# Two attention layers on one core: blocks of 8x16 pixels, two score matmuls, operands by DMA from DRAM scratch

**Profiler page.** How to read it: one execution, slowest core, us unless ns; L and a number is a source line. 1 busy time by engine, 2 the same in 40 slices (tenths; PEclk the granted TensorE clock), 3 DMA queues, 4 the chain that set the end, 5 groups by cost and what they waited for, 6 DMA issues and landing times.

```text
span 4502.5 us, 61513 instructions
## 1 busy us (share of the span) xinstructions
PE 4362.6 (97%) x21040; PEld 3598.8 (80%) x21040; DVE 3098.5 (69%) x2917; ACT 2475.1 (55%) x2624; POOL 1338.8 (30%) x511
## 2 busy tenths in 40 slices
PE   6999999999999999999999999999999999999999
PEld 5977789777897778877788777887778877788777
DVE  4488744887448874488754886558864588645886
ACT  2377633776327764377543775437754377443774
POOL 2233322333222332233322332223332233322332
PEclk9999999999999999999999999999999999999999
DMA  3010221002210022100221002110031100311003
GB/s 117 24 39 10 81 79 42 20 10 85 75 51 11 10 85 76 56 8 12 91 71 50 10 10 101 61 50 10 10 106 57 50 10 10 111 59 43 10 10 115
DMA packets 124724, 217.69 MB, mean 48 GB/s; under 512 B 21936, under 2 KB 97456, under 8 KB 124080
## 3 DMA queue, kind: packets, MB, share of 16 engines
q1 hardware_dynamic: 111968, 164.59, 11.7%
q10 hardware_dynamic: 12544, 50.33, 2.9%
HBM read 188.94 MB, written 54.26 MB: 54 GB/s over the span
## 4 chain that ended last, share of the span: by engine, by line
PE 85%; DVE 8%; issue 5%; ACT 1%; DVEq 0%; DMA 0%; SPq 0%; POOL 0%; ACTq 0%
PE ps L322 11%; PE ps L323 11%; PE ps L324 11%; PE ps L368 8%; PE ps L411 7%; PE ps L413 7%; PE ps L412 7%; PE ps L391 6%; PE ps L389 6%; PE ps L390 6%; PE ps L487 4%; DVE nmax L791 3%; DVE R L796 2%; DVE sumrow L815 1%; DVE R L819 1%
## 5 line engine op out<-in xcount | busy, mean ns | idle before, releaser
L796 DVE TENSOR_TENSOR R<-p,R 128x1024 fp32r<-128x1024 f32 x768 | 1136.5, 1481 | 98.7 <-ACT R L644 92.4
L791 DVE TENSOR_REDUCE nmax<-ps 128x1 f32<-128x1024 f32 x768 | 935.6, 1220 | 269.0 <-PE ps L368 260.2
L322 PE MATMUL ps<-R 128*128 128x512 f32 (+1 forms) x2880 | 1011.5, 351 | 28.6 <-DVE R L819 18.7
L644 ACT ACTIVATE R<-ps 128x1024 fp32r<-128x1024 f32 x768 | 788.9, 1027 | 423.3 <-PE ps L413 420.7
L323 PE MATMUL ps<-R 128*128 128x512 f32 (+1 forms) x2880 | 1002.6, 348 | 0.0
L324 PE MATMUL ps<-R 128*128 128x512 f32 (+1 forms) x2880 | 1002.3, 348 | 0.0
L641 ACT ACTIVATE p<-ps 128x1024 f32<-128x1024 f32 x768 | 787.7, 1026 | 238.6 <-PE ps L391 198.7
L411 PE MATMUL ps<-R 128*128 128x512 f32 x1536 | 617.5, 402 | 40.5 <-DVE R L796 40.3
L1032 POOL TENSOR_TENSOR R<-wraw,R 128x1536 fp32r<-128x1536 f32 x97 | 344.1, 3548 | 1022.1 <-ACT R L622 1020.1
L322 PEld LDWEIGHTS ps<-R 128*128 128x128 f32 x2880 | 547.4, 190 | 106.0 <-DVE R L819 22.1
L323 PEld LDWEIGHTS ps<-R 128*128 128x128 f32 x2880 | 547.9, 190 | 68.8
(11 more groups left out here) (69 smaller groups left out, 4544.8 us busy)
## 6 DMA issues: line engine op xcount, KB each, us to landing
wraw<-in_wqkv SPq DMA_DIRECT2D x74, 768.0 KB, 4.6
k<-recips_scratch SPq DMA_DIRECT2D x96, 256.0 KB, 3.8
q_odd<-state ACTq DMA_DIRECT2D x8, 3072.0 KB, 10.4
v<-state ACTq DMA_DIRECT2D x8, 3072.0 KB, 21.2
state<-v SPq DMA_DIRECT2D x48, 512.0 KB, 4.9
wraw<-in_wproj SPq DMA_DIRECT2D x24, 768.0 KB, 13.5
q_odd<-in_x SPq DMA_DIRECT2D x6, 512.0 KB, 6.7
rowb<-in_v_bias SPq DMA_DIRECT2D x8, 384.0 KB, 4.0
```

Source lines behind the costliest of these rows:

```text
L322: pe.matmul(out, a[0], b[0], start=first, stop=False)
L791: dve.tensor_reduce(nmax[:, e, j:j + 1], D(1) if first and j % 2 else D(2), AX_X, ALU.max, negate=True).then_inc(max_taken, 1)
L796: dve.tensor_tensor(Pl[u % 2], p32[:, u % 2, :], Ph[u % 2], ALU.subtract).then_inc(lo_ready, 1)
```

**Old kernel.**

| what | value |
|---|---|
| median of 3 runs | 4501.88 us (4501.3 to 4503.11) |
| the profiled execution, its own time | 4504.29 us |
| its span in the trace | 4502.5 us |
| granted TensorE clock | 0.998 |
| busy: PE / PEld / VectorE / ScalarE / GpSimd | 97% / 80% / 69% / 55% / 30% |
| chain that ended last: PE / VectorE / issue / ScalarE | 85% / 8% / 5% / 1% |
| DMA moved | 217.69 MB, mean 48 GB/s |

**Reference program.**

```python
# x: (4, 32, 32, 768); two layers, each with 12 heads of 64; S = 1024 tokens
def layer(x, Wqkv, bqkv, Wproj, bproj, rel_h, rel_w):
    q, k, v = split(groupnorm(x, 32) @ Wqkv + bqkv)        # layer 0 has no bqkv
    bias  = einsum('bhwc,hkc->bhwk', q, Rh)[..., :, None]  # Rh = rel_h[h - k + 31]
    bias += einsum('bhwc,wkc->bhwk', q, Rw)[..., None, :]
    attn  = softmax(64 ** -0.5 * q @ k.T + bias)
    return x + (attn @ v) @ Wproj + bproj                  # all in float32
```

**Modification.** Tokens are ordered in blocks of 8x16 pixels, so that a 128-token tile of keys spans 8 rows and 16 columns of the image. The bias and the row maximum then fit as further contraction rows of one matmul: `K1` x `ring` has 64 rows of q (high), 16 rows and 32 rows of bias (high and low) and one of the maximum, 113 in all; `K2` x `Q2` has 64 + 64 rows and adds (high k x low q) and (low k x high q). The splits of q, k and the bias are made in the projection stage, stored to DRAM scratch, and each head's operands are loaded from there. A ring of eight tiles holds the moving operand, one tile for each step. V is split once for all heads, with a column of ones behind each head's 64, which gives the row sums; the weight tiles of the value matmuls have 65 or 64 columns. GpSimd has no work in the attention stage but weight splits. The bias products are moved by one engine each, alternating, and the tables for them come ready from the host.

```diff
-    pe.matmul(out, K3[e][:, ks], Q3[e][:, qs], start=True, stop=False)
-    pe.matmul(out, Kh[e][:, ks], Ql[e][:, qs], start=False, stop=False)
-    last = pe.matmul(out, Kh[e][:, ks], Qh[e][:, qs], start=False, stop=True)
+    if part == 0:
+        pe.matmul(out, K1[e][0:KROWS, ks], ring[0:KROWS, u, qs], start=True, stop=False)
+    else:
+        last = pe.matmul(out, K2[e][:, ks], Q2[e][:, qs], start=False, stop=True)
...
+def load_max_ops(e, p):     # Qm: 64 rows of q, 2 x 32 of bias; Km: 64 rows of k
...
+def load_score_ops(e, p):
+    for dst, what, low in ((K1[e][0:HD, :], "k", 0), (K2[e][0:HD, :], "k", 0), (K2[e][HD:P, :], "k", 1),
+                           (Q2[e][0:HD, :], "q", 1), (Q2[e][HD:P, :], "q", 0)):
+        sp.dma_start(dst.bitcast(F32), split_rows(what, low, p, e * HD, HD)).then_inc(score_ops[e], 16)
+def load_ring(a, e, p):     # two tiles of the ring: 64 rows of q, 2 x 8 and 2 x 16 of bias
+    dst = ring.bitcast(F32)[:, 2 * a:2 * a + 2, :]
...
+def refill(a, e, p, n):
+    sp.wait_ge(sc_done, STEPS * n + 2 * a + 2 - STEPS)
+    sp.sem_inc(gate, 1)
+    load_ring(a, e, p)
+def load_rows(part):        # the row maxima, into row 112 of four tiles
+    dst = R[MAX_ROW:MAX_ROW + 1, part * 4 * S:(part + 1) * 4 * S].bitcast(F32)
+    sp.dma_start(dst, rowf[part * 32:(part + 1) * 32, :].bitcast(F32)).then_inc(rows_loaded[part], 16)
...
-ORDER = ["SSV2V", "SSV3V", "SS4VV", "S5SVV", "6SSVV7", "SSVRV", "VVSS0", "SSVV1"]
+ORDER = ["SSMABC"] * 4 + ["RSSABMC"] + ["SSMABC"] * 3
...
-def split_qk(e, pr, n, v_tiles=None):     # GpSimd, each head
-def split_v(e, pr, n):                    # GpSimd, each head
-def query_high(e, pr):                    # VectorE, each head
-def sum_half(e, g, s, half):              # VectorE, each head
-def key_high(e, pr):                      # ScalarE, each head
-def query_copy(e, pr):                    # ScalarE, each head
+def store_split(lb, what, m):             # SyncE, 18 times a pass, 2 x 512 KB
+def query_split(lb, m):                   # VectorE, projection stage
+def key_high(lb, m):                      # ScalarE, projection stage
+def key_low(lb, m):                       # VectorE, projection stage
+def bias_high(lb, m):                     # ScalarE, projection stage
+def bias_low(lb, m):                      # VectorE, projection stage
+def value_high(lb, d):                    # ScalarE, projection stage
+def value_low(lb, d):                     # VectorE, projection stage
+def max_all(e, n):
+    dve.tensor_copy(nmax_all[:, :, :], nmax[:, e:e + 1, :].to_broadcast([P, STEPS, STEPS])).then_inc(max_spread, 1)
+def row(n):
+    dve.tensor_copy(rowf[0:STEPS * STEPS, :], ps[0:STEPS * STEPS, 4, 0:P]).then_inc(row_ready, 1)
+def normalise_pair(lb, p):                # VectorE now, GpSimd before
+    dve.tensor_tensor(tile, tile, recip[:, :], ALU.mult).then_inc(an_ready, 1)
```

More of the change, by code:

```diff
@@ new lines, in two_layers, with wsplit @@
+        xh = [rtile(2 * k) for k in range(CT)]
+        xl = [rtile(2 * k + 1) for k in range(CT)]
+        ring = rtile(0, STEPS).rearrange("p (v s) -> p v s", v=STEPS)
+        Ph = [rtile(8), rtile(9)]
+        Pl = [rtile(10), rtile(11)]
+        Qm = [rtile(18), rtile(12)]
+        Km = [rtile(19), rtile(13)]
+        K1 = [rtile(20), rtile(15)]
+        K2 = [rtile(21), rtile(16)]
+        Q2 = [rtile(22), rtile(17)]
+        def wsplit(slot, low):
+            o = (12 if slot else 15) * S + low * CT * WC
+            return R[:, o:o + CT * WC].rearrange("p (k n) -> p k n", k=CT)
@@ new lines, in two_layers @@
+        col_table = rtile(18, 4).bitcast(F32).rearrange("p (a n) -> p a n", n=P)
+        stage = [[rtile(23 + 2 * i + low) for low in range(2)] for i in range(2)]
+        recip = sb("recip", [P, S])
+        odd_out = sb("odd_out", [HD + 1, S])
+        p32 = sb("p32", [P, 2, S])
+        row_table = p32[:, :, :].rearrange("p u s -> p (u s)").rearrange("p (a n) -> p a n", n=2 * HW)
+        with nc.sbuf_tensor("images", [P, HEADS * VHEAD], F32) as images:
+            pass
+        V = sb("V", [P, HEADS * VHEAD], F32R)
@@ L105, in two_layers @@
         cvar = sb("cvar", [P, CT])
-        nmax = sb("nmax", [P, 2, TT])
+        nmax = sb("nmax", [P, 2, STEPS])
+        nmax_all = sb("nmax_all", [P, STEPS, STEPS])
         rs = sb("rs", [P, 2 * S // P])
[L112 to L147, removed]
         ps = ctx.enter_context(nc.psum_tensor("ps", [P, 8, HALF], F32))
@@ L187, in two_layers @@
         v_done = sem("v_done")
+        v_dead = sem("v_dead")
+        vh_ready = sem("vh_ready")
         v_evac = sem("v_evac")
[L189 to L197, removed]
+        ones_ready = sem("ones_ready")
+        max_codes = [sem("max_codes0"), sem("max_codes1")]
+        score_codes = [sem("score_codes0"), sem("score_codes1")]
+        max_ops = [sem("max_ops0"), sem("max_ops1")]
+        score_ops = [sem("score_ops0"), sem("score_ops1")]
+        ring_loaded = [sem("ring_loaded%d" % a) for a in range(BA)]
+        rows_loaded = [sem("rows_loaded0"), sem("rows_loaded1")]
         max_done = sem("max_done")
         max_taken = sem("max_taken")
+        max_spread = sem("max_spread")
         row_done = sem("row_done")
@@ L241, in _ @@
         def _(sp):
-            for j in range(FIRST_PIECES):
-                sp.dma_start(xT[:, j, :], x[0, j * P:(j + 1) * P, :]).then_inc(first_loaded[j], 16)
+            for j in range(CT):
+                sp.dma_start(first_x[:, j, :], x[0, j * P:(j + 1) * P, :]).then_inc(first_loaded[j], 16)
             def load_chunk(n, layer, j):
@@ new lines, in load_max_ops @@
+            def load_max_ops(e, p):
+                sp.dma_start(Qm[e][0:HD, :].bitcast(F32), split_rows("q", 0, p, e * HD, HD)).then_inc(max_ops[e], 16)
+                for kind in range(2):
+                    sp.dma_start(Qm[e][HD + kind * HW:HD + (kind + 1) * HW, :].bitcast(F32),
+                                 split_rows("r", 0, p, (2 * kind + e) * HW, HW)).then_inc(max_ops[e], 16)
+                sp.dma_start(Km[e][0:HD, :].bitcast(F32), split_rows("k", 0, p, e * HD, HD)).then_inc(max_ops[e], 16)
@@ new lines, in load_sums, with store_recips, load_recips @@
+            def load_sums(lb, p, g):
+                sp.wait_ge(sum_stored[1], 16 * g + 32)
+                sp.sem_inc(gate, 1)
+                sp.dma_start(rs[:, :], pair_rows(sums_dram, lb, p)).then_inc(rs_loaded, 16)
+            def store_recips(lb, p, g):
+                sp.wait_ge(rs_ready, g + 1)
+                sp.sem_inc(gate, 1)
+                sp.dma_start(pair_rows(recips_dram, lb, p), rs[:, :]).then_inc(rs_stored, 16)
+            def load_recips(lb, p, g):
+                sp.wait_ge(rs_stored, 16 * g + 16)
+                sp.sem_inc(gate, 1)
+                sp.wait_ge(an_ready, g + 1)
+                sp.sem_inc(gate, 1)
+                for e in range(2):
+                    sp.dma_start(recip[own[e], :], head_rows(recips_dram, lb, 2 * p + e).to_broadcast([HD, S])).then_inc(recip_loaded, 16)
@@ new lines, in pair @@
+            def pair(lb, p, first=False, last=False, last_but_one=False):
+                g = PAIRS * lb + p
+                n = 2 * g
+                refill(0, 1, p, n + 1)
+                if not first:
+                    odd_sums(lb, p - 1, g - 1)
+                refill(1, 1, p, n + 1)
+                if not first:
+                    load_sums(lb, p - 1, g - 1)
+                refill(2, 1, p, n + 1)
+                if not first:
+                    store_recips(lb, p - 1, g - 1)
+                if not last:
+                    sp.wait_ge(max_done, STEPS * (n + 2))
+                    sp.sem_inc(gate, 1)
+                    load_max_ops(1, p + 1)
+                else:
+                    sp.wait_ge(pv_done, STEPS * (HEADS * lb + 6) + 2)
+                    sp.sem_inc(gate, 1)
+                    sp.wait_ge(copied, 16 * (lb + 2))
+                    sp.sem_inc(gate, 1)
+                    sp.dma_start(xT[:, :, :], state[bass.ds(lb + 1, 1)].rearrange("a (m p) s -> p (a m) s", p=P)).then_inc(x_loaded, 16)
+                sp.wait_ge(row_ready, n + 2)
+                sp.sem_inc(gate, 1)
+                load_rows(0)
+                refill(3, 1, p, n + 1)
+                load_rows(1)
+                if not first:
+                    load_recips(lb, p - 1, g - 1)
+                if not last:
+                    load_score_ops(0, p + 1)
+                    refill(0, 0, p + 1, n + 2)
+                even_sums(lb, p, g)
+                if last:
+                    load_chunk(lb, lb // B, QKV_CHUNKS + 2)
+                    return
+                refill(1, 0, p + 1, n + 2)
+                refill(2, 0, p + 1, n + 2)
+                if not last_but_one:
+                    sp.wait_ge(max_done, STEPS * (n + 3))
+                    sp.sem_inc(gate, 1)
+                    load_max_ops(0, p + 2)
+                sp.wait_ge(row_ready, n + 3)
+                sp.sem_inc(gate, 1)
+                load_rows(0)
```

(197 more changed lines are left out.)

833 lines of the change are left out of this document (354 added, 479 removed).

**After the run.** The kernel now needs 17.4% more time.

The changed kernel takes 5289.18 us (median of 4 runs, 5251.73 to 5322.07) beside 4502.49 us before: 1.174 times the time of before (95% interval 1.166 to 1.183). The execution that was profiled took 5274.35 us.

The account below looks back on a forecast made before the run. TensorE was taken to bound the attention stage, with VectorE nearly full too. At 23.3 us a head, 96 heads gain about 335 us and the projection stage loses 15: 4502 - 335 + 15, about 4180 us, range 4060 to 4310.

Parts of the forecast that it names:

- Matmuls: Attention stage: 16 of 112 large matmuls leave each head; the 96 left, with two small ones, make 22.7 us at 0.232 each.
- VectorE: Attention stage: subtraction falls from mean 1.44 to 1.22 us without GpSimd beside it; VectorE takes some 21 us a head.
- The projection stage: Projection stage: matmuls stay; splits, stores and ring loading lose 2 us a pass, 15 us in all.
- At the 410 GB/s that a full stretch reached this takes 14 us, beneath the 23: Attention-stage loads: a head's about 5.8 MB load in 14 us at 410 GB/s, less than the head's 23 us.
- this way to lose: Attention-stage loads: many transfers in one queue, behind waits, reach some 200 GB/s; head 29 us, kernel about 4720; slower 0.07.
- The half microsecond of waits: Attention stage: half a microsecond of waits added per head, much for row maxima through a DMA, making 23.3 us a head.

**Why the prediction was wrong.**

The forecast was 4180 us (4060 to 4310) and faster; the kernel took 5289 and is slower. The main cause is the rate at which the operands of each head reach SBUF: they are loaded into 64 partitions and fewer, which takes the DMA engines about twice the time for each packet, and nearly four times into 8 or 16 (316 and 600 ns for 4096 bytes, against 159 into all 128). In the attention stage the DMA is 94% busy at 194 GB/s, and TensorE waits for a load at nearly every head (609 us in 93 waits). With the same number of bytes loaded, most of them into places that take them at full rate (the right contents and the bias rows left out), the kernel took 4640 us: 649 of the 1109 us between forecast and result. With nothing left out, moving 64 of the rows from partitions 0-63 to 32-95 alone gained 176 us.

- **Matmuls.** The forecast took 16 of 112 large matmuls out of a head and counted the rest at 0.232 us. That held: in undisturbed steps (the fastest quarter) twelve take 2.79 us, from one second exp to the next, which is 0.232 us each.
- **VectorE.** The forecast expected the subtraction at 1.22 us with GpSimd idle; it takes 1.225 us, down from 1.44.
- **The projection stage.** The forecast gave it 2 us a pass. From the end of the last exp of a pass to the first of the next the trace before has 239 us, the changed one 246, and the kernels with faster loads 236 to 241. The loss of 7 us a pass is thus a small term, and it goes with faster loads.
- **The step that failed: "At the 410 GB/s that a full stretch reached this takes 14 us, beneath the 23".** That stretch was two loads of 3 MB into all 128 partitions, and its rate was carried over to loads into fewer. In a kernel of loads alone they ran at 403 GB/s into partitions 0-127, at 210 into 0-63, 241 into 0-111, 109 into 16 partitions and 53 into 8. The ring's five transfers go to 64, 8, 8, 16 and 16 partitions, and most other operands to 64. 5.8 MB at the 194 GB/s of the attention stage are 30 us; a head took 34. The forecast named this way to lose ("only some 200 GB/s", 29 us a head, 4720 us) and had the rate right; but it gave many transfers in one queue behind waits as the reason, which was the smaller part, and put 0.07 on being slower at all.
- **The half microsecond of waits.** The forecast added this much to a head, much of it for the row maxima, which pass through a DMA; no measurement stood behind it, and it was too small even with fast loads. In the changed kernel the first load of a head's row maxima is issued 1.5 us after they are ready, since in every second head SyncE first waits for a reciprocal and issues other operands, and then takes 8.5 us to land. With most loads at full rate these are 0.9 and 5.0 us; moving the row maxima to ScalarE's queue then made them 0.05 and 3.2 us and gained 171 us more (4640 to 4470 us). By itself, with the loads slow, the same move gained only 130 us: the row maxima were issued at once, but still took 7.0 us to land. Whether leaving SyncE's order or having another queue gave the gain was not separated.
- **What is left, 290 us (4470 against 4180).** With both repaired, a head takes 26.3 us, not 23.3 (26.7 before, by the same measure, eight times the mean step). TensorE's named waits in that trace include 65 us for the spread of the maxima, 59 for taking them, 58 for the group statistics that now stand in the last pair, 37 for the row maxima and 25 for the subtraction. The lower clock adds some 100 us (estimate: 206 us of matmul time at half clock). Together this is about the size of the 290 us and the 48 that the forecast had allowed for waits; but no run took any of it away, so this part is argued and not shown.
- **The clock.** The mean granted clock fell from 0.998 to 0.913, and rose again to 0.972 with loads and row maxima repaired. The changed kernel's trace has 65 waits of a head's first score matmul of over 4 us, and in 58 of them that matmul starts at half clock, at which two matmuls take 0.85 us instead of 0.46 to 0.52; so such a wait costs more than its length. In the changed kernel 576 us of matmul time stand at half clock, 20 in the kernel before; at full clock they would have taken about 290 us less (estimate). The forecast had no term for this. The Trainium skill says in "TensorE: Matmul & The Clock Gate", Part 1, that the clock follows how busy the array was; the windows agree, with 0.76 where it was busy 30.70 of 50 us.

The loss of 1109 us against the forecast thus divides into 649 for the rate of the loads, 171 for the path of the row maxima, and 290 for the rest; the parts are differences of medians, taken in this order, and include what the clock lost. In the other order the row maxima are 130 and the loads 689. Even with both repaired, and the right contents left out, the kernel gains only 0.7% over before (0.991 to 0.994): 16 matmuls fewer in a head bought little, as the waits grew.

**What to carry to other kernels.**

Before operands are assembled by DMA, count for each transfer which partitions it reaches, and take the rate from a load with that destination, not from the fastest stretch of the trace; a DMA share near 1 at half the known rate is the sign. Where bytes must go to 64 partitions, 32-95 took them at 372 GB/s and 0-63 at 210; transfers into 8 or 16 partitions cost more than their bytes suggest. For a small transfer on which the next stage waits, read two times apart: from ready to its issue, and from its issue to its landing. Here the second was the longer one, and it shrank mostly with the rate of the other loads.

**What the runs showed of the hardware.**

- The destination's place sets a load's rate: 403 GB/s into 0-127, 372 into 32-95, 210 into 0-63 and into 64-127, 206 into 0-31, 109 into 80-95, 53 into 64-71 (there with the engines only half busy, 0.53). That 0-111 reach only 241 was not expected, and no run explains it.
- Reading every DRAM row twice costs nothing: 415 GB/s into 0-127 (403 and 376 with single reads), and 206 into 0-63 (210).
- The lower clock came mostly during long waits: in 58 of the 65 waits of over 4 us of a head's first score matmul, in the changed kernel, the granted clock was at half when that matmul started. In one shorter wait, of 3.4 us, it was 1.00 while TensorE stood idle and fell to 0.50 only when the engine was busy again.
- The Trainium skill says in "DMA: Bandwidth & Descriptors", section "Issuing engines are not separate DMA queues", that issuing from several engines only saves the sequencer's time. Here moving a small transfer to the other queue did more: the row maxima were issued 0.05 us after they were ready instead of 0.9, and landed in 3.2 us instead of 5.0. That was worth 171 us with the engines at a share of 0.70, and 130 with full engines. Which part of it comes from leaving SyncE's waits and which from the queue, no run shows.
